# The second chunk of query weights loaded and multiplied before the first, in a three-part transformer layer on eight cores

## The chip, the cores and the metric

The kernel runs on the eight cores of one Trainium2 chip. Every core runs the same program on its own 2 of the 16 sequences, and no core talks to another. The metric is device microseconds of the slowest core, from the start of the program to its end.

Each core has five engines with queues of their own. TensorE (PE in the profile; PEld is its loading of weights) multiplies matrices into eight PSUM banks, VectorE (DVE) and ScalarE (ACT) work between SBUF and PSUM, GpSimd (POOL) works on SBUF, and SyncE (SP) issues almost all DMAs. An engine takes its instructions strictly in the order written, and waits on semaphores that other engines count up.

## What is computed

Three blocks, each added to x (2 sequences of 128 tokens by 256 per core):

```python
x = x + attn(layernorm(x), Wq, Wk, Wv, Wg, Wd, Wo)     # 16 query heads, 4 key heads, causal, with a gated bias per key
x = x + xattn(layernorm(x), ctx, Wq, Wk, Wv, Wo, gq, gk) # 16 heads, queries and keys normalised (rmsnorm)
x = x + ffn(layernorm(x), router, experts, shared)      # 64 experts, the 8 best per token, and a shared one
```

For the change only the first lines of the first block matter:

```python
q_flat = hidden_states @ Wq                              # 256 x 2048
gate = q_flat @ Wg
bias = (sigmoid(gate) * (v_flat @ Wd)).transpose(0, 2, 1)
```

The outputs are wanted in fp32.

## The kernel before

**Split products.** TensorE's plain fp32 product is replaced nearly everywhere by three passes of a rounded type (fp32r): each operand is split into a high part (a copy to fp32r by ACT) and a low part (the operand less its high part, by DVE or POOL), and `matmul3` (L108) sums low x high, high x low and high x high, lines L111, L112, L113. Preparing a chunk of weights therefore takes `high` on ACT and, for each half of its columns, `low` on DVE or on POOL (lists `LOWS_DVE`, `LOWS_POOL`). A few products with operands that are not worth a split stay plain fp32; the profile counts each as two instructions where its operands need it.

**Weights.** They come from HBM in chunks of 512 KB in the order of the list `CHUNKS` (L41): the four chunks of query weights `("wq", 0..3)`, then wk, wvT, wv, the four of wo, and the chunks of the second block. SP issues one load after the other. There are eight staging buffers (`SLOT_OF_CHUNK`); a chunk that reuses one waits in `slot_free` (L357) for the last reader of the chunk before. wo 1 reuses the buffer of wq 0 and so waits until `whole_query(1)` is done; the context chunk reuses that of wvT and waits for `fold_delta`. SP's queue is in order, so later loads stand behind such a wait.

**The start.** The input rows are normalised (DVE, POOL), turned by TensorE (`turn_rows`, L885) into one PSUM bank, and copied out: whole, as plain fp32 `x_whole` (`whole_rows`, L497, ACT), and as a high and a low part `xs` (`job("rows1", 0)`, ACT L492 and DVE L656). The first chunk of query weights is never split: `whole_query(0)` and `whole_query(1)` (L916) multiply its raw fp32 by `x_whole`, eight plain products of 256 columns in 16 passes. The other three chunks are split, and `query(2)` to `query(7)` (L899) each do 12 passes of `matmul3`. An even query waits for the low half that DVE makes, an odd one for POOL's. Each query fills a PSUM bank, which ACT copies out; two banks alternate in the order of the list `START_JOBS` (L79), and `bank_free` (L867) makes a product wait until the bank's earlier content is copied.

`keep_clock(n, bank)` (L1171) multiplies the identity by itself n times (two passes each) and throws the result away; it only keeps TensorE's activity up. `fold_delta` (L953) is 16 passes of 4 columns; `gates_and_deltas` (L931) 36 passes in tiles of 32 columns that read all the queries; `gather`, `key_biases` and `spread_masks` turn their result into the mask of the attention.

**The order** of everything is written out by hand for each engine: one long line of calls on POOL (L466), ACT (L595), DVE (L832) and PE (L1177). `job(name, i)` on ACT copies the bank of a job out; on DVE it makes the low part. `fold` products fold weights of the second block; `item`, `turn_item`, `squares`, `sums`, `scale` belong to its normalised keys and queries; `scores`, `exp`, `normalise`, `turn`, `values`, `output` are the steps of an attention unit. After the attention the experts run in a loop over `DUOS` (16 of them) with `gates`, `ups`, `share` and `down`.

Of the kernel before, what the change touches and what calls it, by code (L numbers as in the profile page):

```python
# [40 lines left out]
CHUNKS = ([("wq", g) for g in range(4)] + [("wk", 0), ("wvT", 0), ("wv", 0)] + [("wo", g) for g in range(4)]  # L41
# [37 lines left out]
START_JOBS = ([("rows1", 0)] + [("q", i) for i in range(8)] + [("k", 0), ("k", 1), ("v", 0), ("v", 1)])  # L79
JOBS = START_JOBS + [  # L80
    ("fold", 0), ("fold", 1), ("fold", 2), ("fold", 3), ITEMS[0], ("fold", 4), ("fold", 5), ("fold", 6), ITEMS[1], ITEMS[2], ("fold", 7), ("rows2", 0),
    ITEMS[3], ITEMS[4], ITEMS[5], ITEMS[6], ITEMS[7], ("rows2", 1), ITEMS[8], ITEMS[9], ITEMS[10], ITEMS[11], ITEMS[12], ITEMS[13], ITEMS[14],
    ITEMS[15], ("rows3", 0), ("rows3", 1)]
JOB = {j: i for i, j in enumerate(JOBS)}
# [142 lines left out]
def build(nc, a):  # L227
    with ExitStack() as stack:
# [123 lines left out]
        with nc.Block() as block:  # L352
# [48 lines left out]
            def _(pool):  # L401
# [64 lines left out]
                first_norms(), low("wq", 1), low("wq", 2), widen_gates(), low("wq", 3), low("wv", 0), low("wo", 3), low("cwk", 0), normalise(0)  # L466
                low("cwk", 1), item_norm(0), normalise(1), low("cwq", 0), normalise(2), item_norm(1), normalise(3), normalise(4), item_norm(2)
                low("cwq", 1), normalise(5), norm(2), normalise(6), item_norm(3), normalise(7), item_norm(4), item_norm(5), low("cwq", 2)
                item_norm(6), low("cwq", 3), item_norm(7), norm(3), item_norm(8), normalise(8), item_norm(9), normalise(9), item_norm(10)
                item_norm(11), normalise(10), item_norm(12), normalise(11), spread_rows(0), item_norm(13), item_norm(14), normalise(12)  # L470
                gate_up_low(0), spread_rows(1), item_norm(15), normalise(13), normalise(14), norm(4), spread_rows(2), normalise(15), normalise(16)
                spread_rows(3), router_low(), norm(5), gate_up_low(1)
# [6 lines left out]
            def _(act):  # L479
# [117 lines left out]
                high(("wo", 2)), high(("wo", 3)), gate_exp(), job("k", 0), high(("cwk", 0)), high(("ctx", 0)), job("k", 1), high(("cwk", 1))  # L597
                high(("cwq", 0)), job("v", 0), job("v", 1), exp(0), high(("cwq", 1)), job("fold", 0), exp(1), squares(0), job("fold", 1), p_hi(0)
                exp(2), job("fold", 2), o_hi(0), squares(1), p_hi(1), job("fold", 3), exp(3), o_hi(1), turned(0), p_hi(2), squares(2), job("fold", 4)
                exp(4), job("fold", 5), o_hi(2), p_hi(3), job("fold", 6), exp(5), o_hi(3), p_hi(4), turned(1), exp(6), squares(3), turned(2), o_hi(4)  # L600
                p_hi(5), job("fold", 7), exp(7), job("rows2", 0), p_hi(6), squares(4), o_hi(5), high(("cwq", 2)), squares(5), o_hi(6), turned(3)
                p_hi(7), squares(6), turned(4), high(("cwq", 3)), o_hi(7), turned(5), squares(7), exp(8), turned(6), squares(8), turned(7)
                job("rows2", 1), squares(9), exp(9), turned(8), squares(10), p_hi(8), exp(10), squares(11), turned(9), o_hi(8), down_high(0), p_hi(9)
                squares(12), turned(10), exp(11), o_hi(9), squares(13), turned(11), gate_up_high(0), gate_up_high(1), squares(14), turned(12)
                p_hi(10), exp(12), p_hi(11), turned(13), router_high(), o_hi(10), squares(15), turned(14), p_hi(12), o_hi(11), exp(13), exp(14)
                turned(15), p_hi(13), o_hi(12), p_hi(14), exp(15), o_hi(13), job("rows3", 0), p_hi(15), o_hi(14), p_hi(16), o_hi(15), route_exp(0)
                o_hi(16), gate_up_high(2), down_high(1), weights_out(0), job("rows3", 1), route_exp(1), silu_table(), silu(0), gate_up_high(3)
                weights_out(1), down_high(2), down_high(3), silu(1), silu(2), gate_up_high(4), inner_high(0)
# [11 lines left out]
            def _(dve):  # L620
# [211 lines left out]
                stats(0), stats(1), moments(0), moments(1), rows(0), rows(1), job("rows1", 0), low("wq", 1), low("wq", 2), low("wq", 3), pick_rows()  # L832
                low("wk", 0), low("wv", 0), take_delta(), low("wo", 0), gather_rows(), low("wo", 1), take_parts(), low("wo", 2), clamp_gates()
                key_biases(), low("wo", 3), low("cwk", 0), low("ctx", 0), mask(0), row_max(0), job("v", 0), job("v", 1), mask(1), invert(0)
                row_max(1), job("fold", 0), row_max(2), invert(1), sums(0), job("fold", 1), p_lo(0), row_max(3), key_gain(), job("fold", 2), scale(0)
                o_lo(0), invert(2), p_lo(1), sums(1), job("fold", 3), row_max(4), o_lo(1), p_lo(2), invert(3), scale(1), job("fold", 4), sums(2)
                row_max(5), job("fold", 5), o_lo(2), p_lo(3), invert(4), row_max(6), job("fold", 6), invert(5), scale(2), o_lo(3), p_lo(4), row_max(7)
                add(0), invert(6), stats(2), moments(2), sums(3), o_lo(4), p_lo(5), rows(2), job("fold", 7), scale(3), job("rows2", 0), p_lo(6)
                o_lo(5), invert(7), sums(4), sums(5), scale(4), scale(5), o_lo(6), p_lo(7), sums(6), o_lo(7), scale(6), row_max(8), sums(7), add(1)
                stats(3), moments(3), scale(7), invert(8), rows(3), sums(8), row_max(9), job("rows2", 1), scale(8), sums(9), row_max(10), invert(9)  # L840
                scale(9), sums(10), p_lo(8), scale(10), sums(11), o_lo(8), row_max(11), p_lo(9), invert(10), scale(11), sums(12), invert(11)
                scale(12), sums(13), row_max(12), o_lo(9), scale(13), sums(14), p_lo(10), down_low(0), invert(12), scale(14), p_lo(11), o_lo(10)
                row_max(13), sums(15), o_lo(11), row_max(14), p_lo(12), invert(13), scale(15), add(2), stats(4), invert(14), moments(4), p_lo(13)
                o_lo(12), row_max(15), p_lo(14), rows(4), invert(15), o_lo(13), p_lo(15), job("rows3", 0), p_lo(16), o_lo(14), choose_begin(0)
                o_lo(15), o_lo(16), choose_end(0), stats(5), moments(5), rows(5), down_low(1), job("rows3", 1), choose_begin(1), choose_end(1)
                product(0), weigh(0), down_low(2), take_last(), product(1), inner_low(0), product(2), down_low(3)
# [14 lines left out]
            def _(pe):  # L861
# [315 lines left out]
                keep_clock(6, s_ps[0]), turn_rows("rows1", 0), keep_clock(2, s_ps[0]), whole_query(0), whole_query(1), query(2), query(3), query(4)  # L1177
                query(5), query(6), fold_delta(), query(7), gates_and_deltas(), key(0), gather(), key(1), value(0), spread_masks(0), scores(0)
                value(1), scores(1), spread_masks(1), item(0), fold(0), scores(2), item(1), turn(0), fold(1), scores(3), scores(4), fold(2), values(0)
                turn(1), scores(5), fold(3), output(0), values(1), turn_item(0), turn(2), item(2), fold(4), output(1), turn(3), fold(5), values(2)  # L1180
# [81 lines left out]
```

## Time and profile before

| what | value |
|---|---|
| time, median of 3 runs | 229.37 us (229.27 to 230.39) |
| the profiled execution | 228.88 us |
| its span, slowest core (core 4) | 226.7 us |
| spans of cores 0 to 7 | 210.0, 209.6, 225.8, 226.5, 226.7, 224.9, 226.5, 224.7 us |
| mean granted clock of cores 0 to 7 | 1.000, 1.000, 0.862, 0.862, 0.864, 0.867, 0.863, 0.867 |
| busy, core 4 | PE 96%, DVE 65%, ACT 60%, POOL 48% |

The span runs from the first to the last instruction on a core; the time of the execution has 2.2 us around it. The clock is what TensorE was granted, as a share of 2.4 GHz. Only a group of waits or a gap tells whether an engine that is "busy" was delayed: the length of a TensorE instruction is modelled, so starts are read rather than lengths, and passes that follow each other overlap. In the chain of waits a piece is the time that it added to the end.

### The profile page before, as it was taken

What the parts mean: (1) busy time and instruction counts of PE and PEld (TensorE: products, weight loads), DVE (VectorE), ACT (ScalarE), POOL (GpSimd) and SP (SyncE); (2) the same over time, 40 slices, a digit from 0 to 9 for tenths busy, and PEclk for the clock granted to TensorE, in tenths of its full rate; (3) what the DMA queues carried; (4) which work ended last, traced back from release to release, by engine and by line L of the source; (5) the groups of instructions that cost most, each with busy time, mean ns of one, the idle gap of its engine ahead of it and who ended that gap; (6) DMA issues with size and microseconds to landing.
All of it is one profiled execution on the core that took longest, in us unless ns stands there. A gap on an engine that the chain in (4) does not pass through costs nothing.

```text
span 226.7 us, 4135 instructions; the slowest of 8 cores (209.6 to 226.7 us)
## 1 busy us (share of the span) xinstructions
PE 218.6 (96%) x1485; PEld 205.3 (91%) x1485; DVE 147.8 (65%) x293; ACT 135.6 (60%) x312; POOL 108.7 (48%) x99
## 2 busy tenths in 40 slices
PE   2999999999999999999999999899999999999995
PEld 2899689898998889898899999799999999999993
DVE  2245489888898774887767666747556576645653
ACT  2387557787758846588878553366445555566320
POOL 1174031673185096364756540944553654766600
PEclk9988688888888888888888888888889999999999
DMA  6999965742300000610004079714655441000001
GB/s 103 273 344 309 273 213 143 255 139 71 103 39 0 3 0 0 229 65 0 3 3 139 0 258 262 257 64 139 181 202 168 146 142 48 0 3 0 4 0 46
DMA packets 7492, 26.20 MB, mean 116 GB/s; under 512 B 1072, under 2 KB 1968, under 8 KB 7472
## 3 DMA queue, kind: packets, MB, share of 16 engines
q1 hardware_dynamic: 7184, 25.83, 36.5%
q8 instruction: 12, 0.20, 0.3%
q10 hardware_dynamic: 288, 0.11, 0.2%
q14 instruction: 8, 0.07, 0.1%
HBM read 25.67 MB, written 0.26 MB: 114 GB/s over the span
## 4 chain that ended last, share of the span: by engine, by line
PE 94%; DVE 2%; DMA 1%; ACT 1%; issue 0%; ACTq 0%; DVEq 0%
PE bank L111 22%; PE bank L113 21%; PE bank L112 21%; PE bank L997 8%; PE bank L1081 4%; PE bank L1011 3%; PE bank L970 3%; PE bank L1174 3%; PE bank L916 2%; PE bank L1141 2%; PE bank L940 2%; DMA s_ident<-ident 1%; PE bank L978 1%; PE bank L885 1%; PE bank L960 1%; ACT s_probs L515 1%
## 5 line engine op out<-in xcount | busy, mean ns | idle before, releaser
L424 POOL TENSOR_TENSOR s_probs<-s_probs,s_rinv 128x512 f32<-128x512 f32 (+1 forms) x17 | 16.8, 992 | 28.6 <-DVE s_rinv L683 28.6
L765 DVE TENSOR_TENSOR s_act<-bank,s_silu 128x512 f32<-128x512 f32 x16 | 11.0, 690 | 18.5 <-PE bank L113 17.9
L430 POOL TENSOR_TENSOR s_item_rstd<-s_item_var,s_neghalf 128x4 f32<-128x4 f32 x16 | 16.2, 1010 | 14.3 <-DVE s_item_var L711 13.9
L111 PE MATMUL bank<-s_wdnH,s_innerL 128*128 128x256 f32 x64 | 18.4, 288 | 0.0
L112 PE MATMUL bank<-s_wdnL,s_innerH 128*128 128x256 f32 x64 | 18.4, 287 | 0.0
L113 PE MATMUL bank<-s_wdnH,s_innerH 128*128 128x256 f32 x64 | 18.4, 287 | 0.0
L578 ACT ACTIVATE s_silu<-bank 128x512 f32<-128x512 f32 x16 | 9.5, 596 | 14.6 <-PE bank L113 14.6
L585 ACT ACTIVATE s_innerH<-bank 128x512 fp32r<-128x512 f32 x16 | 9.5, 595 | 13.6 <-DVE bank L775 13.6
L440 POOL TENSOR_TENSOR s_wgu3L<-s_raw,s_wgu3H 128x512 fp32r<-128x512 f32 x8 | 11.2, 1421 | 9.9 <-ACT s_wgu3H L554 9.9
L758 DVE TENSOR_TENSOR s_wdnL<-s_raw,s_wdnH 128x512 fp32r<-128x512 f32 x16 | 13.9, 869 | 2.9 <-ACT s_wdnH L561 2.9
L440 POOL TENSOR_TENSOR s_wgu0L<-s_raw,s_wgu0H 128x512 fp32r<-128x512 f32 x8 | 11.1, 1413 | 8.0 <-ACT s_wgu0H L554 8.0
L440 POOL TENSOR_TENSOR s_wgu2L<-s_raw,s_wgu2H 128x512 fp32r<-128x512 f32 x8 | 10.7, 1360 | 6.3 <-ACT s_wgu2H L554 6.3
L492 ACT ACTIVATE s_q<-bank 128x512 f32<-128x512 f32 x16 | 9.6, 598 | 6.9 <-PE bank L113 4.9
L775 DVE TENSOR_TENSOR bank<-s_act,bank 128x512 f32<-128x512 f32 x16 | 11.1, 691 | 4.0 <-PE bank L1141 3.8
L440 POOL TENSOR_TENSOR s_wgu1L<-s_raw,s_wgu1H 128x512 fp32r<-128x512 f32 x8 | 11.5, 1464 | 4.3 <-ACT s_wgu1H L554 4.3
L538 ACT ACTIVATE s_normed<-bank 128x512 f32<-128x512 f32 x16 | 9.5, 596 | 6.6 <-PE bank L113 3.7
L782 DVE TENSOR_TENSOR s_innerL<-bank,s_innerH 128x512 fp32r<-128x512 f32 x16 | 11.0, 688 | 3.8 <-ACT s_innerH L585 3.4
L709 DVE TENSOR_REDUCE s_sums<-s_normed 128x4 f32<-128x512 f32 x16 | 10.9, 680 | 3.8 <-ACT s_normed L538 3.7
L561 ACT ACTIVATE s_wdnH<-s_raw 128x512 fp32r<-128x512 f32 x16 | 9.9, 625 | 5.2 <-PE bank L113 5.1
L111 PEld LDWEIGHTS bank<-s_wdnH,s_innerL 128*128 128x128 f32 x64 | 12.6, 197 | 0.2 <-DVE s_innerL L782 0.2
L113 PEld LDWEIGHTS bank<-s_wdnH,s_innerH 128*128 128x128 f32 x64 | 12.6, 197 | 0.0
L112 PEld LDWEIGHTS bank<-s_wdnL,s_innerH 128*128 128x128 f32 x64 | 12.6, 197 | 0.0
(239 smaller groups left out, 838.5 us busy)
## 6 DMA issues: line engine op xcount, KB each, us to landing
s_raw<-experts SPq DMA_DIRECT2D x16, 768.0 KB, 5.6
s_stage<-attn SPq DMA_DIRECT2D x17, 512.0 KB, 9.2
s_stage<-fold SPq DMA_DIRECT2D x8, 384.0 KB, 3.0
s_X<-x SPq DMA_DIRECT2D x1, 256.0 KB, 3.5
s_stage<-ctx SPq DMA_DIRECT2D x1, 256.0 KB, 5.5
s_raw<-shared SPq DMA_DIRECT2D x1, 256.0 KB, 2.7
out<-s_X SPq DMA_DIRECT2D x2, 128.0 KB, 1.8
s_router<-router SPq DMA_DIRECT2D x1, 66.0 KB, 3.4
```

What stands on the lines that cost most here:

```text
L111: nc.tensor.matmul(out, ll, rh, start=start, stop=False, skip_group_check=True)
L112: nc.tensor.matmul(out, lh, rl, start=False, stop=False, skip_group_check=True)
L113: return nc.tensor.matmul(out, lh, rh, start=False, stop=stop, skip_group_check=True)
L424: nc.gpsimd.tensor_tensor(probs, probs, unit_slot("rinv", u)[:, heads_of(i)].unsqueeze(2).to_broadcast(list(probs.shape)), ALU.mult).then_ ...
L430: nc.gpsimd.tensor_tensor(item_slot("item_rstd", r), item_slot("item_var", r), s["neghalf"][:], ALU.pow).then_inc(sem["item_rstd_ready"], 1)
L440: nc.gpsimd.tensor_tensor(lo[:, half_at:half_at + HALF], raw(d)[:, half_at:half_at + HALF], f32(hi[:, half_at:half_at + HALF]), ALU.subtra ...
L709: nc.vector.tensor_reduce(item_slot("sums", r), s["normed"][r % 2][:], AX.X, ALU.add).then_inc(sem["sums_ready"], 1)
L758: nc.vector.tensor_tensor(s["wdn"][1][:, d % DN_RING, :], raw(d)[:, GATE_UP:DUO_COLS], f32(s["wdn"][0][:, d % DN_RING, :]), ALU.subtract). ...
L765: nc.vector.tensor_tensor(s["act"][:, d % ACT_RING, :], up_ps[d % 2][:], s["silu"][:, d % PAIRED, :], ALU.mult).then_inc(sem["act_ready"], 1)
L775: nc.vector.tensor_tensor(share_ps[d % 2][:], s["act"][:, d % ACT_RING, :], share_ps[d % 2][:], ALU.mult).then_inc(sem["weighed"], 1)
L782: nc.vector.tensor_tensor(s["inner"][1][:, d % PAIRED, :], share_ps[d % 2][:], f32(s["inner"][0][:, d % PAIRED, :]), ALU.subtract).then_in ...
L997: mm = nc.tensor.matmul(s_ps[u % 2][:, h * P:(h + 1) * P], s["q"][:, g * G + h, b * P:(b + 1) * P], k, start=True, stop=True, skip_group_c ...
```

## The change

The second chunk of query weights is loaded first, and `query(2)`, `query(3)` are multiplied ahead of `whole_query(0)` and `whole_query(1)`. The orders of the four engines are written anew all the way to the expert loop, with the same calls in another order. `keep_clock(2)` at the start becomes `keep_clock(8)`. ACT makes the high part of chunk 1 right after that of the rows, and `x_whole` after both; `whole_rows` now waits until the rows' low part is made, and `query(3)`, whose bank held the turned rows, waits for `x_whole`. `fold_delta` stands behind `query(4)` instead of `query(6)`. On DVE `pick_rows` moves from the start to the second block, and `take_parts` stands behind the low halves of wo 2. Ahead of the experts `gates(0)` stands before `logits(1)`.

```diff
-CHUNKS = ([("wq", g) for g in range(4)] + [("wk", 0), ("wvT", 0), ("wv", 0)] + [("wo", g) for g in range(4)]
+CHUNKS = ([("wq", g) for g in (1, 0, 2, 3)] + [("wk", 0), ("wvT", 0), ("wv", 0)] + [("wo", g) for g in range(4)]
...
-START_JOBS = ([("rows1", 0)] + [("q", i) for i in range(8)] + [("k", 0), ("k", 1), ("v", 0), ("v", 1)])
+START_JOBS = ([("rows1", 0)] + [("q", i) for i in (2, 3, 0, 1, 4, 5, 6, 7)] + [("k", 0), ("k", 1), ("v", 0), ("v", 1)])
...
-                first_norms(), low("wq", 1), low("wq", 2), widen_gates(), low("wq", 3), low("wv", 0), low("wo", 3), low("cwk", 0), normalise(0)
+                first_norms(), widen_gates(), low("wq", 1), low("wq", 2), low("wq", 3), low("wv", 0), low("wo", 3), low("cwk", 0), normalise(0)
...
-                    act.wait_ge(sem["job_done"], JOB[("rows1", 0)] + 1)
+                    job_taken(act, ("rows1", 0))
...
-                whole_rows(), job("rows1", 0), high(("wq", 1)), job("q", 0), high(("wq", 2)), job("q", 1), job("q", 2), high(("wq", 3)), job("q", 3)
-                job("q", 4), high(("wk", 0)), job("q", 5), high(("wv", 0)), high(("wo", 0)), job("q", 6), job("q", 7), high(("wo", 1))
+                job("rows1", 0), high(("wq", 1)), whole_rows(), job("q", 2), job("q", 3), high(("wq", 2)), high(("wq", 3)), job("q", 0)
+                high(("wk", 0)), job("q", 1), high(("wv", 0)), job("q", 4), high(("wo", 0)), job("q", 5), job("q", 6), high(("wo", 1)), job("q", 7)
...
-                stats(0), stats(1), moments(0), moments(1), rows(0), rows(1), job("rows1", 0), low("wq", 1), low("wq", 2), low("wq", 3), pick_rows()
-                low("wk", 0), low("wv", 0), take_delta(), low("wo", 0), gather_rows(), low("wo", 1), take_parts(), low("wo", 2), clamp_gates()
+                stats(0), stats(1), moments(0), moments(1), rows(0), rows(1), job("rows1", 0), low("wq", 1), low("wq", 2), gather_rows(), low("wq", 3)
+                low("wk", 0), take_delta(), low("wv", 0), low("wo", 0), low("wo", 1), low("wo", 2), take_parts(), clamp_gates(), low("wo", 3)
...
                         job_taken(pe, ("rows1", 0))
+                        if i == 3:
+                            pe.wait_ge(sem["x_whole_ready"], 1)
                         if i % 2 == 0:
...
-                keep_clock(6, s_ps[0]), turn_rows("rows1", 0), keep_clock(2, s_ps[0]), whole_query(0), whole_query(1), query(2), query(3), query(4)
-                query(5), query(6), fold_delta(), query(7), gates_and_deltas(), key(0), gather(), key(1), value(0), spread_masks(0), scores(0)
+                keep_clock(6, s_ps[0]), turn_rows("rows1", 0), keep_clock(8, s_ps[0]), query(2), query(3), whole_query(0), whole_query(1), query(4)
+                fold_delta(), query(5), query(6), query(7), gates_and_deltas(), key(0), gather(), key(1), value(0), spread_masks(0), value(1)
...
-                keep_clock(10, s_ps[1]), turn_rows("rows3", 1), logits(1), ups(0), gates(0), gates(1), turn_weights(1), ups(1), share(0), gates(2)
-                ups(2)
+                keep_clock(10, s_ps[1]), turn_rows("rows3", 1), gates(0), logits(1), ups(0), ups(1), gates(1), gates(2), turn_weights(1), ups(2)
+                share(0)
```

## Rows read from the trace of the kernel before

**Rows 1.** The cores: span from first to last instruction, mean granted TensorE clock.

```profile
core 0: 210.0 us, clock 1.000
...
core 3: 226.5 us, clock 0.862
core 4: 226.7 us, clock 0.864
core 5: 224.9 us, clock 0.867
```

**Rows 2.** The page, part 1: busy us, share of span, instructions.

```profile
PE 218.6 (96%) x1485; PEld 205.3 (91%) x1485; DVE 147.8 (65%) x293; ACT 135.6 (60%) x312; POOL 108.7 (48%) x99
```

**Rows 3.** What PE waited for, core 4: us in total, times, longest.

```profile
PE bank L111 <- DVE s_xsL L656: 0.9, 1, 0.9
PE bank L111 <- DVE s_pTL L688: 0.2, 1, 0.2
```

**Rows 4.** The page, part 2: tenths in 40 slices of 5.67 us.

```profile
PEclk9988688888888888888888888888889999999999
DMA  6999965742300000610004079714655441000001
```

**Rows 5.** Stretches of core 4: length, busy (instructions), granted clock, DMA share, GB/s.

```profile
24.00:25.00 1.00, 1.00 (x7) 1.00 (x6) 0.56 (x2) 0.00 (x0) 0.00 (x0) 0.50 1.01 311
...
170.00:172.00 2.00, 2.00 (x17) 2.00 (x16) 1.04 (x2) 1.12 (x2) 1.59 (x2) 0.81 0.27 107
...
174.00:176.00 2.00, 2.00 (x19) 2.00 (x18) 1.54 (x3) 1.91 (x3) 0.51 (x1) 1.00 0.81 335
```

**Rows 6.** The chain of waits, core 4, 4 to 32 us: start, us, what.

```profile
8.12 0.85 PE bank L1174 x4
8.97 4.14 PE bank L916 x16
...
14.48 0.13 PE bank L113
...
21.02 2.01 PE bank L960 x16
...
25.36 3.40 PE bank L940 x36
```

**Rows 7.** Timeline of core 4, 0 to 20 us: start, us, instruction, idle before it.

```profile
8.15 0.60 ACT L497 ACTIVATE s_x_whole<-bank 128x512 f32<-128x512 f32 x1 [5.13 <-PE bank L885]
...
8.90 4.21 PE L916 MATMUL bank<-s_x_whole,s_stage 128*128 128x256 f32 x16
9.27 0.69 DVE L656 TENSOR_TENSOR s_xsL<-bank,s_xsH 128x512 fp32r<-128x512 f32 x1 [2.00 <-ACT s_xsH L492]
10.69 1.06 ACT L485 ACTIVATE s_wqH<-s_stage 128x1024 fp32r<-128x1024 f32 x1 [1.45 <-DMA s_stage<-attn]
...
11.77 0.69 DVE L650 TENSOR_TENSOR s_wqL<-s_stage,s_wqH 128x512 fp32r<-128x512 f32 x1 [1.81 <-ACT s_wqH L485]
11.82 3.49 POOL L417 TENSOR_TENSOR s_wqL<-s_stage,s_wqH 128x512 fp32r<-128x512 f32 x2 [5.32 <-ACT s_wqH L485]
...
12.76 0.47 PE L111 MATMUL bank<-s_xsH,s_wqL 128*128 128x256 f32 x1
...
13.06 0.28 PE L112 MATMUL bank<-s_xsL,s_wqH 128*128 128x256 f32 x1
```

**Rows 8.** The chain of waits, core 5, 4 to 32 us.

```profile
8.88 3.69 PE bank L916 x16
...
20.40 2.01 PE bank L960 x16
...
24.13 2.75 PE bank L940 x36
```

**Rows 9.** What SP's queue waited for, core 4: us in total, times, longest.

```profile
SPq L386 <- PE bank L916: 4.4, 1, 4.4
```

**Rows 10.** A stretch of core 3, columns as in group 5.

```profile
147.00:148.00 1.00, 1.00 (x6) 1.00 (x6) 0.57 (x3) 0.52 (x1) 0.00 (x0) 0.50 0.05 18
```

More of the change, by code:

```diff
@@ L599, in _ @@
[L599 to L602, printed above, removed]
@@ new lines, in _ @@
+                high(("wo", 2)), high(("wo", 3)), job("k", 0), gate_exp(), high(("cwk", 0)), job("k", 1), high(("ctx", 0)), high(("cwk", 1))
+                job("v", 0), job("v", 1), high(("cwq", 0)), high(("cwq", 1)), job("fold", 0), exp(0), squares(0), job("fold", 1), exp(1), p_hi(0)
+                job("fold", 2), squares(1), exp(2), job("fold", 3), o_hi(0), p_hi(1), high(("cwq", 2)), job("fold", 4), exp(3), p_hi(2), o_hi(1)
+                turned(0), squares(2), job("fold", 5), exp(4), o_hi(2), turned(1), p_hi(3), squares(3), job("fold", 6), exp(5), o_hi(3)
@@ new lines, in _ @@
+                high(("cwq", 3)), p_hi(4), job("fold", 7), exp(6), o_hi(4), p_hi(5), turned(2), squares(4), job("rows2", 0), turned(3), p_hi(6)
+                o_hi(5), squares(5), exp(7), squares(6), o_hi(6), turned(4), p_hi(7), turned(5), squares(7), o_hi(7), squares(8), turned(6), exp(8)
+                turned(7), squares(9), job("rows2", 1), exp(9), p_hi(8), turned(8), squares(10), exp(10), turned(9), squares(11), o_hi(8)
+                gate_up_high(0), p_hi(9), turned(10), squares(12), exp(11), turned(11), o_hi(9), p_hi(10), down_high(0), squares(13), turned(12)
@@ L835, in _ @@
[L835 to L842, printed above, removed]
@@ new lines, in _ @@
+                low("wk", 0), take_delta(), low("wv", 0), low("wo", 0), low("wo", 1), low("wo", 2), take_parts(), clamp_gates(), low("wo", 3)
+                key_biases(), low("cwk", 0), low("ctx", 0), key_gain(), job("v", 0), mask(0), job("v", 1), row_max(0), mask(1), job("fold", 0)
+                row_max(1), invert(0), sums(0), job("fold", 1), row_max(2), p_lo(0), job("fold", 2), invert(1), row_max(3), invert(2), job("fold", 3)
+                o_lo(0), p_lo(1), scale(0), sums(1), job("fold", 4), row_max(4), scale(1), o_lo(1), p_lo(2), invert(3), sums(2), job("fold", 5)
@@ new lines, in _ @@
+                row_max(5), o_lo(2), row_max(6), invert(4), p_lo(3), job("fold", 6), scale(2), invert(5), sums(3), o_lo(3), p_lo(4), scale(3)
+                job("fold", 7), add(0), invert(6), stats(2), o_lo(4), moments(2), p_lo(5), rows(2), sums(4), job("rows2", 0), row_max(7), scale(4)
+                o_lo(5), sums(5), p_lo(6), invert(7), scale(5), o_lo(6), sums(6), p_lo(7), scale(6), sums(7), o_lo(7), scale(7), row_max(8), sums(8)
+                add(1), stats(3), moments(3), invert(8), rows(3), row_max(9), scale(8), job("rows2", 1), sums(9), row_max(10), scale(9), invert(9)
@@ new lines, in _ @@
+                sums(10), p_lo(8), scale(10), sums(11), o_lo(8), invert(10), row_max(11), scale(11), p_lo(9), sums(12), scale(12), pick_rows()
+                invert(11), o_lo(9), p_lo(10), sums(13), row_max(12), scale(13), sums(14), o_lo(10), p_lo(11), invert(12), scale(14), down_low(0)
+                sums(15), o_lo(11), row_max(13), p_lo(12), scale(15), invert(13), row_max(14), o_lo(12), add(2), row_max(15), invert(14), stats(4)
+                p_lo(13), moments(4), invert(15), rows(4), p_lo(14), o_lo(13), job("rows3", 0), p_lo(15), o_lo(14), p_lo(16), down_low(1)
@@ L848, in _ @@
+                choose_begin(0), o_lo(15), o_lo(16), choose_end(0), stats(5), moments(5), rows(5), take_last(), job("rows3", 1), choose_begin(1)
+                product(0), choose_end(1), down_low(2), down_low(3), weigh(0), product(1), product(2), inner_low(0)
                 for i in range(LAG, DUOS + 1):
@@ new lines, in _ @@
+                values(0), turn(1), scores(5), fold(4), values(1), turn(2), output(0), item(2), turn_item(0), scores(6), fold(5), output(1), values(2)
+                turn_item(1), turn(3), item(3), fold(6), output(2), values(3), turn(4), scores(7), fold(7), output(3), values(4), turn(5)
+                turn_item(2), item(4), output(4), turn_rows("rows2", 0), values(5), turn(6), turn_item(3), item(5), item(6), turn_item(4), output(5)
+                values(6), item(7), turn(7), turn_item(5), output(6), values(7), turn_item(6), item(8), scores(8), output(7), turn_item(7), scores(9)
```

47 lines of the change are left out of this document (17 added, 30 removed).

## Prediction

> **What bounds the kernel now.** I read the spans of the cores first. Core 4 ends last, at 226.7 us with a mean granted clock of 0.864; core 5 needs 224.9; core 0 keeps a clock of 1.000 and ends at 210.0, and core 1 is like it [rows 1]. So the time is that of a core whose TensorE is slowed down, and the next question is whether TensorE is what it waits for. The busy table says 96% for PE against 65% for the next engine [rows 2]. "Busy" can hide waiting, so I read the waits of PE: after the first load there is one wait of 0.9 us, for the second half of the normalised rows ahead of the experts, and one of 0.2 us [rows 3]. Between 9 us and the end, then, TensorE has 1.1 us of waits in all: a new order of the other engines' work can gain at most that, while anything that puts TensorE's work off by 1 us puts the end off by about 1 us. The clock row shows where the pace changes: full speed in the first two slices, 0.8 from the third slice on (it begins at 11.3 us), 0.6 in a part of one, and 0.9 or more from slice 31 on [rows 4]. The stretches show both ends: at 170 us the clock is 0.81 with 17 matmuls in 2 us, at 174 us it is 1.00 with 19, and at 24 us it is 0.50, its lower level of 1.2 GHz [rows 5].
>
> **The start, step by step.** Today TensorE turns the rows (until 8.12 us), does 2 clock-keeping products, and begins whole_query at 8.90, because the plain products need only the raw chunk and x_whole, which ACT copies first (8.15, 0.60 us) [rows 6, 7]. The split of the second chunk runs under them: its high part begins at 10.69, when the chunk lands, takes 1.06, its low half follows on DVE at 11.77 for 0.69 [rows 7]. All of this is hidden under 16 plain passes.
>
> After the change query(2) comes first, and nothing hides its split. The second chunk now has the place in the DMA queue that the first had, whose plain products began at 8.90 without a wait for a DMA; so it is there by then. ACT writes the rows' high part at 8.15 instead of x_whole, and the chunk's high part behind it, at 8.15 + 0.60 = 8.75 at the latest [rows 7]. Ready: 8.75 + 1.06 = 9.81. DVE is free by then (the rows' low part takes 0.69 from about 8.77) and needs 0.69 for the low half: 10.50, with a few hundredths for the two signals 10.55. That is when query(2) can start, not 8.90.
>
> The clock-keeping products go from 2 to 8, so 6 more, 12 passes. At the lower level a pass costs 0.85 / 4 = 0.21 [rows 6], at the upper level half of that. On a core like 4, whose clock reaches the upper level about 1 us after the plain products start, 16 passes from 8.12 on end at about 10.75; at the upper level throughout they would end at 9.9. So they fill the wait, and on core 4 they overrun it by 0.2. Useful work starts at 10.55 (core 5) to 10.75 (core 4): 1.65 or 1.85 us later.
>
> Two small terms. Core 4's plain stretch, with the switch to split products, runs from 8.90 to 13.11, 4.2 us; core 5's takes 3.69 [rows 6, 8]. The 0.5 between them is the first passes at the lower level. After the change the clock-keeping passes take the slow part, so core 4 gets 0.5 back. And the first split pass behind a plain one lasts 0.47 instead of 0.28 [rows 7]; that switch now happens twice in the start, +0.2. Core 4: 1.85 - 0.5 + 0.2 = 1.55. Core 5: 1.65 + 0.2 = 1.85. The slowest core is of the first kind now; I take **+1.5**.
>
> **What else moves, and its cover.**
> query(3) needs POOL's half of the chunk: 9.85 + half of 3.49 (two low halves are one row [rows 7]) = 11.6. query(2), 12 passes of 0.13 [rows 6], runs until about 12, so it costs nothing; without that cover it would cost 1. Its new wait on x_whole (copied by 10.5) is met too; behind it on PE stands everything, but nothing waits.
> whole_query(0) needs the first chunk, now second in the queue: landed by 10.69 [rows 7], wanted at 13.5.
> SP: the load of wo 1 reuses the first chunk's buffer and waits for whole_query(1); SP waits 4.4 us there today [rows 9] and will be released at about 17.5 instead of 13.1 (two queries and the plain products later). Queued behind it are wo 2, wo 3, the context chunks and the first fold. DMA is 90% busy or more from 5.7 to 28 us [rows 4], so the eight loads issued before keep the engines fed; the bound is 0 to 4.5 us of landing. ACT's copy of wo 1 now stands ahead of its copy of query(7), which PE finishes at 26 or later, so even 4 us late it costs at most 1.1 of copying. I take 0, since the DMA row shows a queue that isn't empty.
> fold_delta moves ahead of query(5), so the context load that waits for it goes out earlier: gain hidden.
> take_parts on DVE is now behind the two low halves of wo 2 (2 x 0.69), with key(0) on PE as cover (some 1.6 us, 12 passes of 0.13): 0, or up to 1 if that chunk is late.
> pick_rows leaves the start of DVE; gates(0) goes ahead of logits(1). Both changes lie beside the 0.9 wait [rows 3], which stays: both orders want the same rows. From both sides, the new order in the middle costs between -1.1 (all waits gone) and +1.0 (the loss above). Nearest to it are the rows of PE's waits, which are near zero; I take 0.
>
> **The clock.** Core 4 is at 0.81 from the third slice to about 172 us, with TensorE as busy after its release as before [rows 4, 5], while cores 0 and 1 are never slowed [rows 1]. If the whole stretch moves with the start of dense work, the sum stays +1.5; I take this, as nothing else near 11 us begins on the slow cores. If only its begin moves and its end stays at 172, 1.5 us run at 1.00 instead of 0.81, a gain of 0.3. If neither moves, the work put off runs at 0.81, and core 5's 1.85 become 1.85 / 0.81 = 2.3.
> The Trainium skill (TensorE: Matmul & The Clock Gate, Part 1, the note on the peak-current limiter) says that once three cores of a die run dense matmuls the die is taken to 13/16 of the clock and held there while the load lasts. The value agrees with the 0.81 of [rows 5]; a whole die, and for as long as the load lasts, does not agree with [rows 1, 5]. By that rule the end would have nothing to do with the begin, and the sum would be 1.5 - 0.3 = 1.2.
>
> **Sum.** 228.88 (profiled execution: span 226.7, and 2.2 around it) + 1.5 = 230.4. That execution lies 0.5 below the median of the three runs, 229.37, which is what the result will be compared with: 229.37 + 1.5 = **230.9**. A measurement of this kernel tells some 0.5% (1.15 us) from no change.
>
> **Rivals.**
> 1. Not slower: the lower clock level at 24 us goes away. On core 4 fold_delta starts at 21.02 and the gates end at 28.76; on core 5, which doesn't fall to 0.50, 20.40 and 26.88 [rows 6, 8]: 1.3 us for the fall. fold_delta's narrow passes and the gates' narrow tiles are now three queries apart instead of one. If that keeps every slow core at 0.81, the slowest gains 1.3 and the time is 229.6. For it: the fall came right after fold_delta. Against: fold_delta itself is as long as before, and core 3 falls at 147 us, elsewhere, and ends at the same 226.5 [rows 1, 10]. It decides only if both falls stay away on all slow cores.
> 2. Faster: rival 1, the waits of 1.1 us gone as well, and a start without core 4's overrun (1.55 - 0.2 = 1.35): 229.37 + 1.35 - 1.3 - 1.1 = 228.3, 0.5% less. For it speaks that the whole order is rewritten; against, that the 0.9 has its producers in the same order as before.
> 3. The slow clock never sets in, because the load rises in another way at the start: then every core is like core 0, 210.0 + 2.2 + 1.85 = 214. For: core 0 shows it, like core 1 [rows 1]. Against: the other six don't, and the same passes run.
> 4. Slower still: take_parts or the copy of wo 1 waits: 231.9.
> 5. The change doesn't do what it says: the second chunk lands no earlier (10.69), as when the DMAs share the engines. Then its high part starts 1.9 later than 8.75, and so does query(2): 232.8.
>
> **How the numbers follow.** Forecast 0.50, rival 1 0.24, rival 2 0.10, rival 3 0.04, rival 4 0.08, rival 5 0.04. The forecast's own range goes from core 4's start without the overrun and with only the begin of the slow clock moving (1.35 - 0.3 = 1.05) to core 5's 2.3: 230.4 to 231.7; a fifth of it lies within 0.5%. Slower: 0.40 + 0.08 + 0.04 = 0.52; same: 0.10 + 0.24 = 0.34; faster: 0.14. The range takes in rivals 1 and 4 and most of 2's neighbourhood: 228.6 to 232.4.
>
> **What would show it.** Right: in the timeline the first split pass at 10.4 to 10.8 on a core where x_whole's products began at 8.9, the plain products from 13.4 on, SP's wait for them twice as long, PE's wait list as short as now, busy PE up by about the 1.5. Wrong: a first split pass before 10 (split cheaper than priced) or after 11.5 (rival 5); no row of 0.50 on any slow core (rival 1); a new PE wait above 0.5 us (rival 4); a slowest core at clock 1.000 (rival 3).

## The result and the profile after

| | before | after |
|---|---|---|
| time, median | 229.54 us (9 runs, 229.27 to 230.69) | 231.46 us (9 runs, 230.94 to 232.44) |
| ratio after / before | | 1.0086, 95% interval 1.0067 to 1.0105 |
| profiled execution | 228.88 us | 231.72 us |

The changed kernel is 1.9 us slower, by the interval 1.5 to 2.4. The forecast was +1.5.

The spans of the cores after, and the page of the slowest (part 1, then two rows of part 2), which answer to [rows 1, 2, 4]:

```profile
core 1: 229.3 us, clock 0.865
...
core 3: 228.9 us, clock 0.864
...
core 5: 227.7 us, clock 0.869
...
PE 219.5 (96%) x1497; PEld 206.1 (90%) x1497; DVE 147.5 (64%) x293; ACT 135.7 (59%) x312; POOL 107.8 (47%) x99
...
PEclk9998688888888888888888888888888999999999
DMA  6999943734200063000000599417155431000001
```

PE has 12 more instructions (the six more rows of clock-keeping products) and 0.9 us more busy time. The clock row has kept its shape, but the 0.8 begins and ends one slice later. Here all eight cores have it; cores 0 and 1 of [rows 1] had been spared.

The start of core 1 in the timeline (start, us, instruction, idle before it), which answers to [rows 7], and what SP's queue waited for [rows 9]:

```profile
7.92 2.07 PE L1176 MATMUL bank<-s_ident 128*128 128x128 f32 x16
...
8.65 1.05 ACT L485 ACTIVATE s_wqH<-s_stage 128x1024 fp32r<-128x1024 f32 x1
8.79 0.69 DVE L656 TENSOR_TENSOR s_xsL<-bank,s_xsH 128x512 fp32r<-128x512 f32 x1 [1.51 <-ACT s_xsH L492]
...
9.73 0.69 DVE L650 TENSOR_TENSOR s_wqL<-s_stage,s_wqH 128x512 fp32r<-128x512 f32 x1 [0.26 <-ACT s_wqH L485]
...
10.57 0.36 PE L111 MATMUL bank<-s_xsH,s_wqL 128*128 128x256 f32 x1 [0.58 <-DVE s_wqL L650]
...
13.52 3.62 PE L918 MATMUL bank<-s_x_whole,s_stage 128*128 128x256 f32 x16
...
SPq L386 <- PE bank L918: 9.7, 1, 9.7
```

The first split pass starts at 10.57, the plain products at 13.52. SP waits 9.7 us for them instead of 4.4. On core 5 the first split pass is at 10.28, against 8.88 for the first plain one of [rows 8]. On seven cores it lies between 10.28 and 10.77. Core 0 is the exception: ACT waited there for the load of the second chunk, and TensorE stood still for 2.2 us.

```profile
9.83 1.06 ACT L485 ACTIVATE s_wqH<-s_stage 128x1024 fp32r<-128x1024 f32 x1 [1.42 <-DMA s_stage<-attn]
...
11.75 0.36 PE L111 MATMUL bank<-s_xsH,s_wqL 128*128 128x256 f32 x1 [2.19 <-DVE s_wqL L650]
```

Core 0 ends at 229.2 us, 0.1 us before the slowest.

What PE of core 1 waited for after its first load (total, times, longest), which answers to [rows 3]:

```profile
PE bank L111 <- POOL s_wgu1L L440: 1.0, 1, 1.0
PE bank L885 <- DVE s_xn L642: 0.9, 1, 0.9
PE bank L111 <- DVE s_wqL L650: 0.6, 1, 0.6
```

The third line is the start. The first is the old wait ahead of the experts under another name. The second is new: TensorE waits 0.9 us to turn the second sequence's rows for the second block. The timeline of core 5 around it, after and then before:

```profile
92.97 0.30 PE L113 MATMUL bank<-s_woH,s_oTH 128*128 128x256 f32 x1
...
94.75 0.55 POOL L405 TENSOR_TENSOR s_rstd<-s_var,s_neghalf 128x1 f32<-128x1 f32 x1 [0.46 <-DVE s_var L638]
95.27 1.04 POOL L424 TENSOR_TENSOR s_probs<-s_probs,s_rinv 128x512 f32<-128x512 f32 x1
95.34 1.12 DVE L642 TENSOR_SCALAR s_xn<-s_X,s_mv,s_rstd 128x256 f32<-128x256 f32 x1 [0.58 <-POOL s_rstd L405]
...
96.61 0.46 PE L885 MATMUL bank<-s_ident,s_xn 128*128 128x128 f32 x2 [0.94 <-DVE s_xn L642]
```

```profile
89.73 0.30 PE L113 MATMUL bank<-s_woH,s_oTH 128*128 128x256 f32 x1
...
91.51 0.55 POOL L405 TENSOR_TENSOR s_rstd<-s_var,s_neghalf 128x1 f32<-128x1 f32 x1 [0.46 <-DVE s_var L638]
...
92.10 0.41 DVE L642 TENSOR_SCALAR s_xn<-s_X,s_mv,s_rstd 128x256 f32<-128x256 f32 x1
...
93.78 1.02 POOL L430 TENSOR_TENSOR s_item_rstd<-s_item_var,s_neghalf 128x4 f32<-128x4 f32 x1 [1.71 <-DVE s_item_var L711]
93.80 0.44 PE L885 MATMUL bank<-s_ident,s_xn 128*128 128x128 f32 x2
...
94.77 1.04 POOL L424 TENSOR_TENSOR s_probs<-s_probs,s_rinv 128x512 f32<-128x512 f32 x1
```

Before, `s_xn` took 0.41 us with POOL idle and was there 1.3 us early. POOL's order had item_norm(8) between norm(3) and normalise(8), which kept the normalising of `s_probs` 2.7 us away. After, item_norm(8) stands ahead of norm(3), so that operation follows at once, and `s_xn` takes 1.12 us beside it. On cores 0, 3 and 5 this operation took 1.12 us in every trace with the new order that was kept of after, e2 and e4 (described below), and 0.41 to 0.42 in those of before and e1, which have the old one.

On PE one step fewer (item or turn_item) lies between output(7), which feeds these rows and whose last pass is the first line of each timeline, and their turning. PE took 4.1 us from that pass to the turning before (89.73 to 93.80); after, it took 3.6 (92.97 to 96.61), of which 0.94 is the wait, so its work there is 2.7. PE thus comes 1.4 us earlier and `s_xn` 0.7 us later than the old order had it; together they use up the 1.3 us and leave most of the wait. The larger share is PE's.

### The profile page after: what moved, and what is told of

It is laid out like the page before. It is cut to its first block, busy times and chain, and to the rows that moved or that the text cites. A ratio compares the mean times of both kernels' runs of the same rounds, so it can differ in the third digit from the quotient of the medians.

```text
span 229.3 us, 4159 instructions; the slowest of 8 cores (227.7 to 229.3 us)
## 1 busy us (share of the span) xinstructions
PE 219.5 (96%) x1497; PEld 206.1 (90%) x1497; DVE 147.5 (64%) x293; ACT 135.7 (59%) x312; POOL 107.8 (47%) x99
## 4 chain that ended last, share of the span: by engine, by line
PE 92%; DVE 2%; POOL 2%; DMA 1%; ACT 1%; issue 0%; DVEq 0%
PE bank L111 22%; PE bank L112 21%; PE bank L113 21%; PE bank L999 7%; PE bank L1013 4%; PE bank L972 4%; PE bank L1083 3%; PE bank L1143 2%; PE bank L918 2%; DMA s_ident<-ident 1%; PE bank L1176 1%; PE bank L942 1%; POOL s_wgu1L L440 1%; PE bank L980 1%; PE bank L885 1%; PE bank L962 1%
## 5 line engine op out<-in xcount | busy, mean ns | idle before, releaser
L430 POOL TENSOR_TENSOR s_item_rstd<-s_item_var,s_neghalf 128x4 f32<-128x4 f32 x16 | 16.1, 1009 | 20.9 <-DVE s_item_var L711 20.7
L440 POOL TENSOR_TENSOR s_wgu0L<-s_raw,s_wgu0H 128x512 fp32r<-128x512 f32 x8 | 10.6, 1345 | 10.5 <-ACT s_wgu0H L554 10.5
L716 DVE TENSOR_TENSOR s_normed<-bank,s_item_rstd 128x512 f32<-128x512 f32 x16 | 10.9, 682 | 3.1 <-POOL s_item_rstd L430 3.1
```

The source lines that it names most:

```text
L430: nc.gpsimd.tensor_tensor(item_slot("item_rstd", r), item_slot("item_var", r), s["neghalf"][:], ALU.pow).then_inc(sem["item_rstd_ready"], 1)
L440: nc.gpsimd.tensor_tensor(lo[:, half_at:half_at + HALF], raw(d)[:, half_at:half_at + HALF], f32(hi[:, half_at:half_at + HALF]), ALU.subtra ...
L716: nc.vector.tensor_tensor(s["normed"][r % 2][:], heads(item_ps[r % 2][:]), item_slot("item_rstd", r).unsqueeze(2).to_broadcast([P, G, HD]) ...
```

## The experiments

All edits are small. "Slowed" is a pair of cores (0 and 1, 2 and 3, ...) that fell to 0.81: in every trace the two of a pair fall and rise within 0.3 us of each other. One slowed pair sets the time of a run, so runs of one kernel can lie near 216 or near 230 us; there I count pairs instead of comparing medians.

| kernel | pairs slowed | runs with none slowed |
|---|---|---|
| before, in the three series | 65 of 68, 55 of 68, 41 of 44 | none |
| after | 33 of 36 | none |
| e1_start_only, e2_order_only, e4_rows_later | 51 of 52, 24 of 24, 23 of 24 | none |
| e3_keep2 | 2 of 24 | 4 of 6: 215.06 to 217.67 us |
| e5_before_gap | 18 of 40 | 1 of 10: 218.51 us |
| e6_start_keep2 | 3 of 32 | 5 of 8: 214.53 to 216.97 us |
| e7_keep5 | 4 of 16 | 1 of 4: 216.00 us |
| e8_thin | 3 of 20 | 2 of 5: 216.19, 217.37 us |
| e9_start_keep0 | 0 of 24 | 6 of 6: 215.38 to 216.97 us |
| e10_first_six | 16 of 16 | none |
| e11_gap_behind | 8 of 20 | 1 of 5: 218.55 us |
| e12_before_keep0_gap | 3 of 20 | 2 of 5: 214.98, 216.40 us |

**The start alone** (e1). The kernel before with the new start, everything from `fold_delta` on as before:

```diff
-keep_clock(2, s_ps[0]), whole_query(0), whole_query(1), query(2), query(3), query(4)
+keep_clock(8, s_ps[0]), query(2), query(3), whole_query(0), whole_query(1), query(4)
```

(with CHUNKS, START_JOBS, the two waits and the first two lines of ACT's order as in the change)

> The kernel before with the start of the change alone: chunk 1 loaded first, query(2) and query(3) ahead of the plain products, 8 clock-keeping products, ACT's order up to the copy of wo 3; fold_delta and all orders after it as before. Theory A (the whole +1.9 us comes from the start): +1.7 to +2.1 us against the kernel before. Theory B (the start costs 1.65 at its head, less what a later begin of the 0.81 stretch gives back, and the rest comes from a wait of 0.9 us before the turning of the second rows in the new order): +0.8 to +1.2. Theory C (the clock alone decides, the delay is hidden): 0, within 0.3. In the trace, A and B want the first split pass at 10.3 to 10.8 and no wait of TensorE before the turning of the second rows.

230.54 us, ratio 1.0048 (1.0032 to 1.0065): +1.1, by the interval 0.7 to 1.5. In the traces the like cores differ by more: core 1, without a fall to 0.50, ends at 226.5, core 5 of [rows 1] at 224.9, +1.6. No new PE wait appears on core 1. So the start carries over half of the loss, and not all of it.

**The rest alone** (e2). The changed kernel with the start of before:

```diff
-keep_clock(8, s_ps[0]), query(2), query(3), whole_query(0), whole_query(1), query(4), fold_delta()
+keep_clock(2, s_ps[0]), whole_query(0), whole_query(1), query(2), query(3), query(4), fold_delta()
```

> The changed kernel with the start of before: chunk 0 first, 2 clock-keeping products, plain products first, ACT's order up to the copy of wo 3 as before; fold_delta behind query(4) and all other orders as in the changed kernel. Theory A: 0, within 0.3 us of the kernel before. Theory B: +0.8 to +1.2, with TensorE's wait of 0.9 us before the turning of the second rows in the list of waits. Theory C: anything that goes with the place of the 0.50 stretch; no wait needed.

231.03 us, ratio 1.0069 (1.0045 to 1.0093): +1.6, by the interval 1.0 to 2.1. The rest costs something by itself; theory A falls. PE's wait of 0.9 for `s_xn` stands in its list (cores 1, 3 and 4), as theory B wanted, but the loss is larger than that theory's +0.8 to +1.2. By the medians it costs more alone than on top of the start (231.46 - 230.54 = 0.9, from two series), and 1.1 + 1.6 is not 1.9; with intervals of half a microsecond either way that is hardly clear of the noise. One reason for a loss above 0.9 shows in the windows of a like core, of this kernel and of before (length, PE, PEld, DVE, ACT, POOL busy, clock, DMA share, GB/s):

```profile
174.00:176.00 2.00, 2.00 (x17) 2.00 (x17) 1.25 (x3) 1.64 (x3) 0.88 (x1) 0.81 0.72 301
```

```profile
174.00:176.00 2.00, 2.00 (x20) 2.00 (x19) 1.93 (x3) 0.87 (x2) 2.00 (x2) 1.00 0.02 6
```

Both fell to 0.81 at 13.4 us, but before was released at 173.0 (core 7), this kernel at 176.5 (core 3).

**The new wait** (e4). The turning moved behind the next scores:

```diff
-item(9), turn_rows("rows2", 1), scores(10), turn(8)
+item(9), scores(10), turn_rows("rows2", 1), turn(8)
```

> The changed kernel with the turning of the second rows moved behind scores(10) on TensorE (1.1 us of work put ahead of the wait). Theory B: 0.9 us less than the changed kernel, so +0.8 to +1.2 us against the kernel before, and no wait for the normalised rows at that place. Theory A: the same as the changed kernel, +1.7 to +2.1, since the wait is only met later.

231.22 us, ratio 1.0074 (1.0049 to 1.0098): 0.2 less than the changed kernel, which the two intervals don't tell from nothing, and not the 0.9 of theory B. The waits of core 2, after the first load:

```profile
PE bank L111 <- POOL s_wgu1L L440: 1.0, 1, 1.0
PE bank L1083 <- DVE s_xsL L656: 0.5, 1, 0.5
```

The 0.9 is gone, but 0.5 of it comes back at the next step that needs the other half of the same rows. That leaves a gain of 0.4: from its first split pass to its end a core without a fall to 0.50 takes 217.0 to 217.1 us (cores 0, 2, 6), against 217.3 to 217.8 in the changed kernel (cores 2, 4 to 7).

**The clock-keeping products** (e3). The changed kernel with 2 rows of them, as before:

```diff
-turn_rows("rows1", 0), keep_clock(8, s_ps[0]), query(2)
+turn_rows("rows1", 0), keep_clock(2, s_ps[0]), query(2)
```

> The changed kernel with 2 clock-keeping products at its start instead of 8. Theories A and B: the products only fill a wait, so the time stays that of the changed kernel, +1.7 to +2.1 us against before, within 0.3 us of it. Theory C (the products put off the begin of the 0.81 stretch from 13 to 18 us): the stretch begins at 13 to 15 us again, and the time moves by 0.3 to 0.8 us.

All theories missed this. In four of six runs no pair is slowed; they run 215.06 to 217.67 us, ratio 0.9428 (0.9384 to 0.9472) to before. In the other two one pair is slowed, and they take 230.77 and 231.48 us. The page of the slowest core, and what PE of core 0 waited for:

```profile
PEclk9969999999999999999999999999999999999999
...
PE bank L111 <- DVE s_wqL L650: 2.0, 1, 2.0
PE bank L885 <- DVE s_xn L642: 1.8, 2, 1.3
```

TensorE now stands still for 2.0 us ahead of the first split pass, waits more elsewhere, and where no pair is slowed the kernel is 13 us faster than before and 15 us faster than the changed one, because the stretch at 0.81 doesn't set in. Six rows of thrown-away products cost the change all that it could have gained.

**What keeps the 0.81 away.** First, the new start alone with 2 rows (e6), and the kernel before with a gap (e5: TensorE waits for a chunk that it needs only later):

```diff
-keep_clock(8, s_ps[0]), query(2), query(3), whole_query(0)    (the start alone)
+keep_clock(2, s_ps[0]), query(2), query(3), whole_query(0)
...
-keep_clock(2, s_ps[0]), whole_query(0)                        (before)
+keep_clock(2, s_ps[0]), chunk_loaded(pe, ("wq", 1)), whole_query(0)
```

> The kernel before with the start of the change (as in the run of the start alone), and 2 clock-keeping products instead of 8. Theories D and E: no 0.81 stretch on most pairs, 213 to 217 us, and, with the middle of before, no wait ahead of the turning of the second rows, so up to 1 us less than the changed kernel with 2. Theory F (the missing 0.81 stretch needs the new order of the middle too): 229.5 to 231, like the start alone.

> The kernel before, with one more wait on TensorE ahead of whole_query(0): until chunk 1 has landed (about 10 us), so that TensorE stands idle for 1 to 2 us between the 2 clock-keeping products and the plain products. Theory D (an idle stretch of TensorE ahead of the first dense products keeps the 0.81 stretch away): most pairs of cores at a clock above 0.98, spans of 211 to 214 us, time 213 to 217 us. Theory E (it is the new order, split products first, that keeps it away when no clock-keeping is in front): the 0.81 stretch stays, and the delay adds 1 to 2 us, 230.5 to 231.5.

The first: 3 of 32 pairs slowed, and 214.53 to 216.97 us where none is, ratio 0.9381 (0.9309 to 0.9454). The middle is the old one, so theory F falls. The second: 18 of 40 instead of 55 of 68 in the same series. A gap helps the old order too, so the split products needn't come first (against theory E).

Then the count of rows (e7), and whether the engine has to be idle (e8):

```diff
-keep_clock(8, s_ps[0])
+keep_clock(5, s_ps[0])                                        (first)
+keep_clock(2, s_ps[0]), thin_clock(6, s_ps[0])                (second: 6 rows of 16 columns instead of 128)
```

> The changed kernel with 5 clock-keeping products at its start. Theory D: a shorter idle stretch, so the 0.81 stretch comes back on a part of the pairs; since one pair is enough, a median between 217 and 231, nearer 231. Theory G (only the products count, in steps): as with 8, 231 to 231.7, all pairs slowed.

> The changed kernel with 2 clock-keeping products and then 6 products of 16 columns instead of 128 in the place of the other 6: TensorE has instructions but little work. Theory D in the sense of work (columns moved): like 2 products, 215 to 219, most pairs above 0.98. In the sense of issue (an engine that isn't waiting): like 8, 231 to 231.7.

5 rows: 4 of 16 pairs. Thin rows: 3 of 20. The thin rows fill the record as whole ones do: from 7.0 to 10.5 us PE of core 2 is busy 3.42 of 3.50 us there, 3.50 in the changed kernel (core 5); over all cores it is 2.74 to 3.50 there and 2.55 to 3.50 in the changed kernel. So standing still isn't what sets the two apart; TensorE multiplied less. The differences between 2, 3 and 4 slowed pairs in so few runs say nothing.

Then where the work must be missing, ahead of the turning (e10) or behind the plain products (e11):

```diff
-keep_clock(6, s_ps[0]), turn_rows("rows1", 0), keep_clock(8, s_ps[0])
+turn_rows("rows1", 0), keep_clock(8, s_ps[0])                 (ahead of the turning)
...
-whole_query(1), query(4)
+whole_query(1), job_taken(pe, ("q", 1)), query(4)             (behind the plain products)
```

> The changed kernel without the first 6 rows of products that keep TensorE at work while the first rows are awaited; the 8 behind the turning of these rows stay. As many products are taken away as in e3_keep2, but ahead of the turning. Theory D: TensorE is still at work from the turning to the first split products, so all pairs are slowed: 231 to 232.5 us, or up to 1 us more where the turning and the products run at the lower level. Theory H (how much TensorE does in the whole start): most pairs escape, median 215 to 218 us where none is slowed.

> The changed kernel with TensorE waiting, behind the plain products and ahead of the next split product, until ScalarE has taken the second plain result: 1.2 to 1.6 us without work at 16.5 to 18 us, before the stretch at 0.81 began in the changed kernel (17.2 to 19.2 us). All products that keep TensorE at work stay. Theory D: the stretch at 0.81 sets in all the same, time 232.0 to 233.2 us (the wait added to 231.5). Theory H (load of the start up to the moment at which the clock falls, wherever it is taken away): part of the pairs escape, and runs without a slowed pair stand at 215 to 218 us.

Ahead of the turning it doesn't help: all 16 pairs slowed, 233.03 us, ratio 1.0127 (1.0100 to 1.0154). Behind the plain products it does, which theory D denied: 8 of 20 slowed. Windows of core 5 of the first and of core 3 of the second:

```profile
3.00:7.00 4.00, 0.00 (x0) 0.00 (x0) 1.51 (x7) 0.02 (x1) 0.71 (x1) 1.00 0.94 217
7.00:10.50 3.50, 3.22 (x17) 3.25 (x18) 1.67 (x4) 2.03 (x3) 0.71 (x2) 1.00 1.03 318
10.50:16.00 5.50, 5.50 (x40) 5.24 (x40) 0.64 (x2) 2.64 (x4) 1.74 (x2) 1.00 1.01 339
16.00:17.00 1.00, 1.00 (x6) 0.86 (x5) 0.86 (x3) 1.00 (x3) 1.00 (x1) 0.87 1.00 352
17.00:28.00 11.00, 11.00 (x99) 9.96 (x99) 7.75 (x10) 7.75 (x11) 3.41 (x3) 0.81 0.92 293
```

```profile
10.50:16.50 6.00, 5.85 (x38) 5.54 (x39) 0.99 (x4) 3.30 (x5) 2.23 (x2) 1.00 1.01 344
16.50:18.50 2.00, 0.96 (x6) 0.54 (x5) 2.00 (x2) 2.00 (x4) 2.00 (x2) 1.00 0.58 221
18.50:28.00 9.50, 9.50 (x100) 8.50 (x99) 6.23 (x9) 6.13 (x9) 1.72 (x2) 1.00 0.95 262
```

In the first, TensorE did nothing until 7 us, then worked without a break, and fell at 16.3. In the second, TensorE waited 1.0 us at 17 us, when the clock was still full, and this core kept it full, as 12 of 20 pairs did. So in these runs work left out between the turning and the fall helped, on either side of the first dense products, and work left out ahead of the turning didn't.

**No such products at all behind the turning**, in either start (e9 with the new one, e12 with the old):

```diff
-keep_clock(8, s_ps[0]), query(2)                              (the start alone)
+query(2)
...
-keep_clock(2, s_ps[0]), whole_query(0)                        (before)
+chunk_loaded(pe, ("wq", 1)), whole_query(0)
```

> The kernel before with the start of the change alone, and no products between the turning of the first rows and the first split products (8 rows of them in the changed kernel, 2 in the run e6_start_keep2, which ran in 214.5 to 217.0 us where no pair of cores was slowed, with 3 of 32 pairs slowed). Theory D (a stretch without work on TensorE just ahead of the first dense products keeps the 0.81 stretch away): the stretch without work grows from some 1.6 to some 2 us, slowed pairs become fewer still, 0 to 2 of 32, and the median stands at 214.5 to 216.5 us. Theory H (only how much TensorE does in the whole start counts): the same direction, as this run takes away more yet; it is told from D by the other runs of this call. Against both: were the pairs slowed as often as in the kernel before, the median would be 230 to 231 us.

> The kernel before with TensorE waiting ahead of its plain products until the second chunk has landed, and without the 2 rows of products behind the turning (e5_before_gap kept these and had 18 of 40 pairs slowed). Theory D: the longer stretch without work leaves fewer than 10 of 40 in the same share, under a quarter of the pairs, and runs without a slowed pair stand at 212 to 216 us, 1 to 1.5 us under those of e6_start_keep2, since the plain products begin earlier. The other reading (the split products must come first, the order decides): as many slowed as in e5_before_gap, 35 to 60 per cent, and the median at 229 to 230.5 us.

The first slows none of 24 pairs, beside 41 of 44 for the kernel before in the same series: 215.74 us, ratio 0.9393 (0.9369 to 0.9417). That is 14 us less than before, and its slowest run is 12 us ahead of the fastest of before. The second slows 3 of 20; its two runs without a slowed pair, 214.98 and 216.40 us, are not the 1 to 1.5 us below e6 that were expected. From the first: a row of part 2 of the page, waits of core 3, and a window of core 2:

```profile
PEclk9999999999999999999999999999999999999999
...
PE bank L111 <- DVE s_wqL L650: 2.5, 1, 2.5
PE bank L111 <- DVE s_xsL L656: 1.0, 1, 1.0
...
10.50:15.00 4.50, 4.50 (x26) 4.47 (x26) 0.00 (x0) 0.70 (x2) 0.76 (x1) 0.62 0.99 310
```

TensorE waits 2.5 us for the split and runs its first passes partly at 0.50 (mean 0.62 on core 2). Both are small against what the full clock returns.

The row of nines misleads here. On core 0 the record of the clock begins only at 16.9 us, and what lies ahead of that is shown as 1.00. The passes tell more. Two microseconds of split passes, core 3 of the changed kernel and then core 0 of e9:

```profile
11.00:13.00 2.00, 2.00 (x19) 2.00 (x18) 0.00 (x0) 0.60 (x1) 0.30 (x1) 1.00 1.01 336
```

```profile
11.00:13.00 2.00, 2.00 (x10) 2.00 (x11) 0.00 (x0) 0.00 (x0) 0.75 (x1) 1.00 0.98 336
```

A pass follows the last after 0.213 us on core 0 of e9 until 16.0 us, against 0.119 at full clock in the changed kernel: half the pace, the lower level. All eight cores of e9 do most of their first 24 split passes so.

That leaves a second reading of these runs. With less to do ahead of them, TensorE makes its first dense products at the lower level, and that, rather than the missing products themselves, may be what spares a pair. In the kept traces of e3, e5 to e9 and e12, 26 of 28 pairs escaped. In 21 of the 26 at least one core of the pair made 7 or more of its first dense passes at half pace; in the two slowed pairs, both of e5, none did. Nor did core 0 of the changed kernel, which stood still for 2.2 us ahead of its first split pass, and its pair fell. But five pairs escaped at full pace (all four of e7, one of e6), as did the four of e11, and in e10 cores 1 to 4 made 5 or 6 passes at half pace and fell. So the lower level isn't needed for an escape, and no run here separates it from the missing work.

## Why the prediction was right, and where it was wrong

**The bound** was read rightly: TensorE on cores at 0.81, and delays of the start reach the end.

**The start** was +1.5. Useful work begins at 10.28 (core 5) and 10.57 (core 1); the forecast had 10.55 and 10.75. The path was the one priced: high part of the chunk behind that of the rows, then DVE's low half. On core 0 a term was missing: the chunk was not "there by then" but only at 9.83, and the first split pass came at 11.75. By the spans the start alone costs +1.6 on a like core, by the medians +1.1 (0.7 to 1.5); the 1.5 lies at the edge.

**The cover.** query(3), x_whole, the first chunk and wo 1 cost nothing, as taken: no wait for them stands in PE's list, and SP's longer wait reached no one. The waits that rival 4 named stayed away, but its sign, a new PE wait above 0.5 us, came at another place (the middle, below). Rival 5, a late second chunk, held in the profiled execution on core 0 alone, where its sign (a first split pass after 11.5) is met.

**The middle at 0** is the step that failed. It measured +0.9 on top of the start and +1.6 alone, the latter beyond the working's own bound. The working had the bounds (-1.1 to +1.0), but chose the middle value from "the rows of PE's waits, which are near zero". Near zero means no slack was lost yet, not that there was much: the rows for the second block were 1.3 us early, and the new order takes that away on three engines at once (the operation runs 0.7 us longer beside POOL's, PE has one step less in between and comes 1.4 us earlier). A wait of 0.9 is what is left. Place and shares are read from the two timelines; putting item_norm(8) back behind norm(3) wasn't tried, and e4 only moved the step that waits. The rest of the 1.6 (the later release, some tenths) is not taken apart.
The Trainium skill (SBUF — State Buffer, "Who interferes with whom") says that a tensor_scalar of DVE can take the ports that it shares with GpSimd, and that the one that comes second waits for the whole instruction of the other. The rows agree in the main: POOL began 0.07 us earlier, held 1.04 us, and DVE ended 0.15 us after it, which is less than the 0.41 us that the operation takes alone, so DVE can't have waited for the whole of POOL's with all of its work still to do. No run here separates the two operations.

**The clock** moved whole, as taken: from 12.9 - 14.0 to 172.8 - 173.9 us before, from 17.2 - 19.2 to 177.4 - 178.7 after, some 160 us in both. It moved by 4 to 5 us and not by 1.5. The plain products moved as far (their last pass begins at 16.5 instead of 12.2 on core 5), but they don't fix the fall: in e10 cores 4 to 7 fell at 16.1 to 16.5, while these products were still running. What sets the moment stays open.

**Rival 1** (the fall to 0.50 goes away): it stayed, on cores 1 and 3, which end at 229.3 and 228.9 us. Of the others core 0 with its late chunk ends at 229.2, the rest at 227.7 to 228.6.

**Rival 3** (0.81 never sets in, 214 us) had 0.04, with "the same passes run" against it. For the change itself this held: in all nine runs at least one pair was slowed. But the mechanism was the largest thing in the kernel, and the trace before showed it: two of eight cores at 1.000, 15 us earlier. The working costed the 12 more passes as filling a wait, hence at 0.2 or nothing. In this start a row of products that fills a wait is not free: with 2 rows instead of 8 the same change was 5.7% faster than before in four of six runs.

Taken together: +1.5 and 0 forecast, +1.1 and +0.9 measured. By these medians the sum was near by luck: two terms missed in opposite directions, by 0.4 and 0.9.

## What to carry to other kernels

When some cores run a whole kernel at a lower granted clock and others don't, ask first what TensorE does in the microseconds before the fall; a wait there can be worth more than any work that fills it. Filler products belong only where a run without them is slower. Read the pace of the passes beside the row of the clock: here it showed half the pace where the row said full. When an order is written anew, list for each step that TensorE needs how early it comes today and which neighbour it gets on the engine that makes it; a row of waits near zero tells neither.

## What the runs showed of the hardware

- The 0.81 is not a level that this load must have. Where TensorE multiplied less between the turning of the rows and the first products (e3, e5 to e9, e12), 33 of 176 pairs took it, 18 of them in e5; in before, after, e1, e2, e4 and e10, without such a relief, 308 of 332. How much is enough the runs don't tell, nor whether the lower level in the first dense passes does it.
- In every kept trace it goes by pairs of cores, not by dies. In the profile of e1 three pairs are slowed and the fourth, of the same die as cores 4 and 5, is not:

```profile
core 4: 227.0 us, clock 0.867
core 5: 227.4 us, clock 0.863
core 6: 212.3 us, clock 0.999
core 7: 211.6 us, clock 0.998
```

- Once begun it lasts 159 to 164 us in every kept trace that has it, and ends under unchanged work: in e1, core 1, 17 matmuls in 2 us at 174 us at 0.81, and 19 at 179 us at 1.00. The Trainium skill (TensorE: Matmul & The Clock Gate, Part 1, the note on the limiter) has a whole die, as long as the load lasts; these rows disagree with both. Two executions of the kernel before, of which no trace was kept, agree with it on one die: in those of 235.23 and 235.06 us cores 0 to 3 had a mean clock of 0.814 to 0.822, which leaves little time at 1.00.
- A split pass follows the last after 0.133 us at 0.81 and 0.119 at 1.00 (core 5 after, at 20.5 and 10.7 us): 1.12 times, not 1 / 0.81 = 1.23. By that the forecast's price of a delay at 0.81 (2.3 for 1.85) was too high; an estimate from these two spacings is 2.1.
